# One transformer layer with experts: spreads of the gate weights moved and paired, a shorter gate, 2 KB moves, the last deviations by a root

## The chip, the cores and the metric

The kernel runs on all 8 cores of one Trainium2 chip as one program; each core has its own data and the cores exchange nothing. The metric is the time of one execution in microseconds (us) on the slowest core. A core has five engines that run side by side and wait for each other by semaphores: PE (TensorE, matrix products into PSUM; PEld is its weight load), DVE (VectorE), ACT (ScalarE), POOL (GpSimd) and SP (SyncE, which here only issues transfers). Each engine works through its own queue in order.

## The reference

x is 4 x 1024 x 128. One layer of attention with 16 heads of 64 (causal), a residual and a layer norm without scale, then a mixture of experts on the normed rows and the same norm again. In short:

```
z = softmax(q k^T / 8, causal) / 8 @ v            # [b, h, s, d]
x1 = norm(x + z.reshape(b, s, h * d) @ proj)      # no transposition of heads back: a row of 1024 is 16 tokens of one head
scores = softmax(x1 @ gate_w.T)                   # 16 experts
w, i = top_k(scores, 2); combine[t, i] = w        # not renormalised
out = norm(x1 + sum_e combine[t, e] * (silu(x1 Wg_e) * (x1 Wu_e)) Wd_e + (silu(x1 Sg) * (x1 Su)) Sd)
```

norm(y) = (y - mean) / sqrt(var + 1e-5). All is float32.

## The kernel before, in words

A core takes one batch and 8 of the 16 heads, as four pairs; a pair gives 128 output rows (a row tile), so a core ends with 512 rows, 4 tiles, in two chunks of 256.

**Attention loop** (turns, two per query block of 128, one per head): scores on PE in three float32r products (high and low parts), the row maximum on DVE (L932), the exponential on ACT (L806), the scaling by the reciprocal row sum on POOL (L354), transposition on PE (L586), copies to SBUF by ACT and DVE, and the product with v (`weighted_values`, L606). Work for other stages is hung into fixed turns: the projections of the next pair, `project_out` of the pair before, the gate of the first chunk, the first gate and up products of the experts.

**Output projection of a pair** (`take_z` L819, `move_z` L287, `project_out` L618). ACT copies z from PSUM, sorted by the token's place in its row of 16; four moves (SBUF to SBUF, rows of 256 bytes at the target) bring it to `zs`, where for each of 8 pairs of tokens the 128 weights of PE lie side by side; then 8 products of 128 x 128 in float32 (16 records, two per product) give 128 rows. For the last pair SP issues two of the moves and ACT, behind its copy, the other two. `first_moments`, POOL's `deviation` (variance plus eps, then the power -0.5) and `first_norm` make x1; it is transposed (L624) and split by ACT (L823) and DVE (L960).

**Gate of a chunk** (`gate_logits`, `gates`): DVE adds the two parts of the logits, takes the row maximum, subtracts it; ACT takes the exponential (`gate_exp`); DVE sums, inverts, scales, takes the two largest (MAX8), their places, compares them with a row of numbers (hits), multiplies and adds: the weights of the 16 experts. PE transposes them (L639), ACT copies them to `cT` (L832).

**Experts of a chunk**: nine hidden tiles of 128 (tile 0 is the shared expert, 1 to 8 hold two experts each). `gate_up` (L474) is six products of 256 columns per tile; ACT takes `silu` (L849), DVE multiplies (`gated`, L1034). `expert_weights` (L690) spreads the two experts' weights over 128 partitions by a product with a 0/1 matrix into one of two PSUM banks in turn, DVE multiplies (`weighted`, L1041), and `down` (L707) adds the tile to both row tiles of the chunk. A spread waits until the product two before it is done. In the first chunk this follows the last attention product; in the second the last three routed tiles go first through row tile 2 and then through row tile 3.

**End of a chunk**: `add_rows` (L1047) adds x1, `last_moments` (L1052, L1054) takes mean and variance, POOL the deviation (L441, L444), DVE `last_norm` (L1058), and SP sends the tile out (L344), in the order of the tiles.

The order on each engine is written out by hand. `LATE_GATES` (L116) puts the second chunk's gate steps between its gated products. A wait by `at_least_apart` is an instruction of its own that counts a semaphore on. Every change of the function on ACT between exponential and silu costs a table load (`ACT_TABLE_LOAD`), which a small activation of `warm` brings about early.

Of the kernel before, what the change touches and what calls it, by code (L numbers as in the profile page):

```python
# [109 lines left out]
WEIGHT_RING = 2  # L110
# [5 lines left out]
LATE_GATES = [range(0, 5), range(5, 7), range(7, 8), range(8, 10), (), ()]  # L116
# [14 lines left out]
def layer(nc, d, out):  # L131
    with ExitStack() as ctx:
# [6 lines left out]
        def sem(name):  # L139
# [36 lines left out]
        zs = sb("zs", [P, HP, 2, DH])  # L176
# [15 lines left out]
        logit = sb("logit", [P, TT, NE])  # L192
        nmax = sb("nmax", [P, TT, 1])
        lg = sb("lg", [P, TT, NE])
        ex = sb("ex", [P, TT, NE])
        esum = sb("esum", [P, TT, 1])
        einv = sb("einv", [P, TT, 1])
        sc = sb("sc", [P, TT, NE])
        top = sb("top", [P, TT, 8])
# [45 lines left out]
            sem("res_done"), sem("stats2_done"), sem("var2_done"), sem("veps2_done"), sem("rstd2_done"), sem("ob_done"))  # L245
        stored = sem("stored")
# [32 lines left out]
        def weight_bank(c, k):  # L279

            return [ps_z[:, 0:CHUNK], [ps_s[:, 1, BANK:BANK + CHUNK], ps_m[:, 0:CHUNK]][c]][k % WEIGHT_RING]

# [3 lines left out]
        def move_z(engine, n, head, odd):  # L286
            engine.dma_start(zs[odd * DH:(odd + 1) * DH, :, head, :],  # L287
                             zt[n % 2][head * DH:(head + 1) * DH, odd]
                             .rearrange("p (q r) -> p q r", r=DH)).then_inc(z_moved, 16)

        with nc.Block() as block:
            @block.sync
            def _(sp):
# [36 lines left out]
                for n in range(NPAIR):  # L330


                    sp.wait_ge(z_done, (n + 1) * MT)
                    if n > 0:
                        sp.wait_ge(m_filled, M_OF["out", n - 1] + 1)
                    for head in range(2):
                        for odd in range(2 if n < NPAIR - 1 else 1):
                            move_z(sp, n, head, odd)
                    if n + 2 < NPAIR:
                        swap_heads(n + 2, 0)  # L340
                        swap_heads(n + 2, 1)
                for t in range(NPAIR):
                    sp.wait_ge(ob_done, t + 1)
                    sp.dma_start(out[t * P:(t + 1) * P, :], ob[:, t, :]).then_inc(stored, 16)  # L344
# [3 lines left out]
            def _(pool):  # L348
# [117 lines left out]
                for t in range(NPAIR):  # L466
                    deviation(1, t, t + 1, var2_done, t + 1, veps2_done, rstd2_done)

            @block.tensor
            def _(pe):  # L470
# [142 lines left out]
                def project_out(n):  # L613
                    pe.wait_ge(z_moved, (n + 1) * 64)
# [67 lines left out]
                def expert_weights(c, k):  # L682

                    if k == 1:
                        pe.wait_ge(m_freed, M_OF["wT", c] + 1)
                        pe.wait_ge(sel_steps, 2)
                    if c == 0 and k == 2:
                        pe.wait_ge(z_done, GROUPS)
                    at_least(pe, hid_done, c * ROUTED + max(k - WEIGHT_RING, 0))
                    nc.tensor.matmul(weight_bank(c, k), sel[:, HIDDEN[k], :], cT[:, c, :], start=True,  # L690
                                     stop=True).then_inc(b_done, 1)

                def down(c, k, tiles=range(TT)):
# [10 lines left out]
                    else:  # L704
                        pe.wait_ge(hid_done, c * ROUTED + k)
# [9 lines left out]
                for turn in range(LAST_TURN):  # L715
# [16 lines left out]
                for k in range(EARLY + len(FFN_TURNS), NT):  # L732
                    gate_up(k)
                    expert_weights(0, k - NT + 3)
                for k in range(2):
                    down(0, k)
                    expert_weights(0, k + 3)
                shared(("out", NPAIR - 1))
                for k in range(2, NT - 2):
                    if k < ROUTED - 2:  # L740
                        expert_weights(0, k + 3)
                    down(0, k)
                shared(("xT", NPAIR - 1))
                for k in range(NT - 2, NT):
# [7 lines left out]
                for k in range(1, 3):  # L752
                    expert_weights(1, k)
                for k in range(UNROUTED + 1, NT):
                    gate_up(NT + k)
                for k in range(3, 5):
                    expert_weights(1, k)
                for k in range(5):
                    down(1, k)
                    if k + 5 < NT:  # L760
                        expert_weights(1, k + 5)
# [24 lines left out]
            def _(act):  # L786
# [23 lines left out]
                def take_z(gm):  # L810
# [3 lines left out]
                    if m == 0:  # L814
                        at_least(act, z_moved, (n - 1) * 64)
                    rows = 2 * P // H
                    dst = zt[n % 2][:, :, :].rearrange("p o (q i) -> p o q i", q=HP)[:, :, :, m * rows:(m + 1) * rows]
                    src = ps_z[:, 0:2 * P].rearrange("p (i q o) -> p o q i", q=HP, o=2)
# [76 lines left out]
                for head in range(2):  # L895
                    move_z(act, NPAIR - 1, head, 1)
                for k in range(6, NT):
# [8 lines left out]
                for k in range(UNROUTED, NT):  # L906
                    silu(NT + k)

            @block.vector
            def _(dve):  # L910
# [52 lines left out]
                GATE = 9  # L963

                def gate_logits(c):
# [3 lines left out]
                    nc.vector.tensor_reduce(logit[:, :, :], parts, AX.X, ALU.add).then_inc(m_freed, 1)  # L969
                    dve.wait_ge(m_freed, M_OF["logits", c] + 1)  # L970
                    nc.vector.tensor_reduce(nmax[:, :, 0], logit[:, :, :], AX.X, ALU.max).then_inc(gate_steps, 1)
                    dve.wait_ge(gate_steps, c * GATE + 1)
                    nc.vector.tensor_tensor(lg[:, :, :], logit[:, :, :], nmax[:, :, :].to_broadcast([P, TT, NE]),
                                            ALU.subtract).then_inc(lg_done, 1)

                GATE_PARTS = 10

                def gates(c, part):

                    if part == 0:  # L980
                        dve.wait_ge(ex_done, c + 1)
                        nc.vector.tensor_reduce(esum[:, :, 0], ex[:, :, :], AX.X, ALU.add).then_inc(gate_steps, 1)
                    elif part == 1:
                        dve.wait_ge(gate_steps, c * GATE + 2)
                        nc.vector.reciprocal(einv[:, :, :], esum[:, :, :]).then_inc(gate_steps, 1)
                    elif part == 2:
                        dve.wait_ge(gate_steps, c * GATE + 3)
                        nc.vector.tensor_tensor(sc[:, :, :], ex[:, :, :], einv[:, :, :].to_broadcast([P, TT, NE]),
                                                ALU.mult).then_inc(gate_steps, 1)
                    elif part == 3:  # L990
                        at_least_apart(dve, gate_steps, c * GATE + 4, passed_dve)
                        for t in range(TT):
                            last = nc.vector.max(top[:, t, :], sc[:, t, :])
                        last.then_inc(gate_steps, 1)
                    elif part == 4:
                        at_least_apart(dve, gate_steps, c * GATE + 5, passed_dve)
                        for t in range(TT):
                            last = nc.vector.max_index(topi[:, t, :], top[:, t, :], sc[:, t, :])
                        last.then_inc(gate_steps, 1)
                    elif part == 5:  # L1000
# [193 lines left out]
```

## Time and profile before

| | |
|---|---|
| median of 3 runs | 182.94 us (182.08 to 183.43) |
| the profiled execution | 181.71 us; span of its slowest core (0) 180.1 us, others 178.0 to 180.0 |
| PE, PEld busy on core 0 | 162.0 us (90%), 118.9 us (66%) |
| DVE, ACT, POOL busy | 121.2 (67%), 104.6 (58%), 82.6 (46%) |
| DMA | 13.13 MB in 15323 packets, 9280 of them under 512 bytes |

The span reaches from the first to the last instruction of a core; 1.61 us of the profiled execution lie around it. Busy shares are averages over stages with different limits. A row of the timeline gives the start, the length and in brackets the engine's idle time before it with the one who ended it; PE's neighbouring records overlap, as products are pipelined. The granted clock of 1.00 is 2.4 GHz, 0.50 is 1.2 GHz.

### The profile page before, as it was taken

How to read it: one execution, taken by the hardware profiler on the slowest of the kernel's cores; microseconds unless marked ns; L12 is line 12 of the kernel's file. 1: busy time of each engine (PE TensorE's matmuls, PEld its weight loads, DVE VectorE, ACT ScalarE, POOL GpSimd, SP SyncE). 2: the span in 40 equal slices, each digit the busy share in tenths (PEclk: the TensorE clock that was granted, in tenths of full speed). 3: DMA queues.
4: the chain of work that ended last, by engine and by line, in shares of the span. 5: the costliest groups of instructions: out<-in, count | busy, mean ns of one | idle time of the engine just before them, and what ended most of it. 6: DMA issues, size and time to landing. Idle time of an engine off the chain costs nothing.

```text
span 180.1 us, 5382 instructions; the slowest of 8 cores (178.0 to 180.1 us)
## 1 busy us (share of the span) xinstructions
PE 162.0 (90%) x1668; PEld 118.9 (66%) x1668; DVE 121.2 (67%) x316; ACT 104.6 (58%) x250; POOL 82.6 (46%) x126
## 2 busy tenths in 40 slices
PE   5679998999999899999989999999999996898790
PEld 2346576667567766765776666678677785797690
DVE  1488978886747688574778858576884615448853
ACT  3543488785758478665846866585698805026200
POOL 7499334443725345422443578979677000100303
PEclk9999999999999999999999999999999998799998
DMA  5849983203608000370720018040000004000000
GB/s 106 232 95 233 275 303 85 71 0 78 159 13 206 21 4 0 63 177 0 172 69 0 4 36 197 5 118 5 0 4 0 4 14 102 2 0 4 18 15 29
DMA packets 15323, 13.13 MB, mean 73 GB/s; under 512 B 9280, under 2 KB 11200, under 8 KB 15296
## 3 DMA queue, kind: packets, MB, share of 16 engines
q1 hardware_dynamic: 13952, 12.27, 27.4%
q10 hardware_dynamic: 1344, 0.53, 1.1%
q8 instruction: 14, 0.23, 0.5%
q14 instruction: 13, 0.11, 0.2%
HBM read 4.14 MB, written 0.26 MB: 24 GB/s over the span
## 4 chain that ended last, share of the span: by engine, by line
PE 76%; issue 6%; DVE 5%; ACT 4%; DMA 3%; POOL 2%; ACTq 1%; SPq 1%; POOLq 0%; DVEq 0%
PE ps_z L606 20%; PE ps_t L586 12%; PE ps_s L554 10%; PE ps_m L474 9%; PE ps_s L532 6%; PE ps_m L618 5%; PE ps_s L474 4%; PE ps_t L707 3%; DMA raw<-w_v 3%; ACT probs L806 2%; PE ps_s L517 2%; PE ps_z L474 1%; DVE negmax L932 1%; DVE qk L916 1%; POOL split L393 1%
## 5 line engine op out<-in xcount | busy, mean ns | idle before, releaser
L354 POOL TENSOR_SCALAR probs<-probs,rinv 128x128 f32<-128x128 f32 (+7 forms) x64 | 47.6, 747 | 53.4 <-DVE rinv L938 53.4
L932 DVE TENSOR_REDUCE negmax<-ps_s 128x1 f32<-128x128 f32 (+7 forms) x64 | 48.2, 753 | 13.0 <-PE ps_s L517 12.8
L806 ACT ACTIVATE probs<-ps_s,negmax 128x128 f32<-128x128 f32 (+7 forms) x64 | 47.7, 745 | 6.0 <-DVE negmax L932 5.1
L606 PE MATMUL ps_z<-pt,v 128*64 128x256 f32 (+1 forms) x320 | 38.4, 368 | 0.5 <-DVE pt L783 0.4
L781 ACT COPY pt<-ps_t 128x384 f32<-128x384 f32 (+5 forms) x48 | 23.0, 479 | 24.7 <-PE ps_t L586 24.5
L783 DVE COPY pt<-ps_t 128x384 f32<-128x384 f32 (+5 forms) x48 | 26.5, 553 | 13.9 <-PE ps_t L586 13.9
L586 PEld LDWEIGHTS ps_t<-ident,probs 64*128 64x128 f32 x576 | 23.6, 139 | 9.4 <-issue 8.1
L586 PE MATMUL ps_t<-ident,probs 64*128 64x64 f32 x576 | 28.9, 229 | 0.1
L554 PE MATMUL ps_s<-kq 64*128 64x320 f32 (+3 forms) x96 | 26.0, 376 | 1.9 <-ACT probs L806 1.8
L606 PEld LDWEIGHTS ps_z<-pt,v 128*64 128x64 f32 x320 | 20.9, 136 | 10.1 <-issue 1.8
L554 PE MATMUL ps_s<-qk 64*128 64x320 f32 (+3 forms) x96 | 26.2, 379 | 0.4 <-ACT probs L806 0.2
L441 POOL TENSOR_TENSOR veps<-mv,epst 128x1 f32<-128x1 f32 x8 | 1.5, 190 | 34.6 <-DVE mv L950 17.5
L554 PEld LDWEIGHTS ps_s<-kq 64*128 64x128 f32 x96 | 15.1, 186 | 3.0 <-issue 2.7
L554 PEld LDWEIGHTS ps_s<-qk 64*128 64x128 f32 x96 | 15.1, 186 | 2.7 <-issue 2.5
L474 PE MATMUL ps_m<-split 128*128 128x512 f32 x48 | 15.3, 427 | 0.9 <-POOL split L395 0.6
L532 PE MATMUL ps_s<-qk 64*128 64x128 f32 (+3 forms) x96 | 13.5, 346 | 0.8 <-DVE qk L916 0.6
L517 PE MATMUL ps_s<-hide 64*128 64x128 bf16 (+1 forms) x128 | 13.4, 208 | 0.0
L938 DVE RECIPROCAL rinv<-rowsum 128x1 f32<-128x1 f32 x64 | 10.0, 156 | 4.4 <-ACT probs L806 3.7
L474 PE MATMUL ps_s<-xn,split 128*128 128x256 f32 x84 | 12.1, 290 | 0.8 <-DVE probs L1034 0.8
L806 ACT ACTIVATION_READ_ACCUMULATOR probs<-ps_s,negmax 128x1 f32 x64 | 12.8, 200 | 0.0
L532 PEld LDWEIGHTS ps_s<-qk 64*128 64x128 f32 x96 | 8.8, 186 | 5.1 <-issue 4.7
L474 PEld LDWEIGHTS ps_s<-xn,split 128*128 128x128 f32 x84 | 10.6, 188 | 1.7 <-issue 1.5
(133 smaller groups left out, 209.3 us busy)
## 6 DMA issues: line engine op xcount, KB each, us to landing
kq<-qk SPq DMA_DIRECT2D x8, 512.0 KB, 6.2
kq<-qk SPq DMA_DIRECT2D x8, 256.0 KB, 3.6
raw<-w_gate_up SPq DMA_DIRECT2D x2, 512.0 KB, 7.3
zs<-zt SPq DMA_DIRECT2D x8, 128.0 KB, 2.4
zs<-pt SPq DMA_DIRECT2D x6, 128.0 KB, 2.4
pw<-proj SPq DMA_DIRECT2D x1, 512.0 KB, 7.7
wd<-w_down SPq DMA_DIRECT2D x1, 512.0 KB, 6.3
raw<-w_qk SPq DMA_DIRECT2D x1, 384.0 KB, 6.6
```

The source lines that it names most:

```text
L354: nc.gpsimd.tensor_scalar(row, row, rinv[:, h, g % RING:g % RING + 1], SCALE, ALU.mult, ALU.mult).then_inc(probs_done, 1)
L474: last = nc.tensor.matmul(bank, a[x], b[y], start=i == 0, stop=i == 2 and not open_end)
L517: last = nc.tensor.matmul(tile[:, first:P], hide[rows, version, 0, :], hide[rows, version, 1, first:P], start=False, stop=version == 1)
L532: nc.tensor.matmul(score_tile(g, h), x[rows[h], 0, qt * P:(qt + 1) * P], y[rows[h], 1, 0:w], start=i == 0, stop=False)
L554: nc.tensor.matmul(score_tile(g, h)[:, keys[s]], source[s][rows[s], x, 0, qt * P:(qt + 1) * P], source[s][rows[s], y, 1, keys[s]], start=i ...
L586: last = nc.tensor.transpose(ps_t[:, half, at:at + DH], probs[rows, head, g % RING, kt * P:(kt + 1) * P], ident[rows, rows])
L606: last = nc.tensor.matmul(ps_z[h * DH:(h + 1) * DH, i0 * P:2 * P], v[:, kt, cols], pt[:, h, gm % 2, kt, i0:2, :].rearrange("p i q -> p (i ...
L781: nc.scalar.copy(dst, src).then_inc(evac_act, 1)
L783: nc.vector.tensor_copy(dst, src).then_inc(evac_dve, 1)
L806: nc.scalar.activation(probs[:, h, g % RING, 0:w], score_tile(g, h), ACT.Exp, bias=negmax[:, h, g % RING:g % RING + 1], accum_out=rowsum[: ...
L932: nc.vector.tensor_reduce(negmax[:, h, g % RING:g % RING + 1], score_tile(g, h), AX.X, ALU.max, negate=True).then_inc(max_done, 1)
L938: nc.vector.reciprocal(rinv[:, h, g % RING:g % RING + 1], rowsum[:, h, g % RING:g % RING + 1]).then_inc(rinv_done, 1)
```

## The change

- **Moves.** z is copied in the order of tokens, even and odd apart; two moves per pair instead of four bring 64 partitions of 4 KB to 128 partitions in rows of 2 KB (a partition of `zs` is then 2 d + odd, and `proj` is laid out on the host to match). `project_out` takes each eighth column of `zs` as its weights, a step of 32 bytes. For the last pair SP issues one move and ACT one.
- **First chunk.** Spreads 1 and 2 stand before the last attention product, in banks of their own; spreads 3 and 4 and `down` 0 to 3 with gate_up(7) before the last `project_out`, gate_up(8), spreads 6 to 8 and `down` 4 to 6 behind it. DVE's order follows; ACT takes silu(6) before its last copy of z.
- **Gate.** MAX8 runs on the logits; the two largest logits are subtracted and exponentiated with the row of 16, so search, cast and hits no longer wait for the exponential, and only two values per row are scaled. DVE's adding of row tile 0 moves ahead of the gate.
- **Second chunk.** Spreads and products go in pairs of 512 columns, four instead of eight, in two whole banks in turn.
- **Ends.** POOL norms row tiles 0 and 1 itself. For 2 and 3 ACT takes the root of variance plus eps (a table load ahead of it), DVE the reciprocal and the norm.

The core of the diff; of the lines taken out only those of small spots are shown, the others stand in the kernel above:

```
+BANK_READ = [0, 0, 0, 0, 1, 3, 4, 5]
+PAIRS = ROUTED // 2
-LATE_GATES = [range(0, 5), range(5, 7), range(7, 8), range(8, 10), (), ()]
+LATE_GATES = [range(0, 5), range(5, 7), range(7, 9), (), (), ()]
...
+        def weight_bank(k):
+            left, right = ps_s[:, 0, BANK:BANK + CHUNK], ps_s[:, 1, BANK:BANK + CHUNK]
+            low, first = ps_z[:, 0:CHUNK], ps_m[:, 0:CHUNK]
+            return [right, first, left, low, right, left, low, right][k - 1]
+        def pair_bank(p):
+            return [ps_m, ps_z][p % 2][:, :]
...
-        def move_z(engine, n, head, odd):
-            engine.dma_start(zs[odd * DH:(odd + 1) * DH, :, head, :],
-                             zt[n % 2][head * DH:(head + 1) * DH, odd]
-                             .rearrange("p (q r) -> p q r", r=DH)).then_inc(z_moved, 16)
+        def move_z(engine, n, head):
+            engine.dma_start(zs[:, head * HP * DH:(head + 1) * HP * DH], zt[n % 2][head * DH:(head + 1) * DH, :, :]).then_inc(z_moved, 16)
...
+                    for head in range(2 if n < NPAIR - 1 else 1):
+                        move_z(sp, n, head)
...
+                    sp.wait_ge(*((ob_early, t + 1) if t < TT else (ob_done, t - TT + 1)))
...
+                for t in range(TT):
                     deviation(1, t, t + 1, var2_done, t + 1, veps2_done, rstd2_done)
+                    at_least_apart(pool, rstd2_done, t + 1, passed_pool)
+                    nc.gpsimd.tensor_scalar(ob[:, t, :], res[:, t, :], mv[:, 1, t, 0:1], rstd[:, 1, t, 0:1],
+                                            ALU.subtract, ALU.mult).then_inc(ob_early, 1)
...
-                        last = nc.tensor.matmul(ps_m[:, 0:E], zs[:, q].rearrange("p h r -> p (h r)"), pw[:, q, :],
+                        last = nc.tensor.matmul(ps_m[:, 0:E], zs[:, q:HP * P:HP], pw[:, q, :],
...
+                def expert_weights(k):
                     if k == 1:
+                        pe.wait_ge(m_freed, M_OF["wT", 0] + 1)
                         pe.wait_ge(sel_steps, 2)
+                    elif k == 3:
+                        pe.wait_ge(su_done, 7)
+                    elif k == 4:
                         pe.wait_ge(z_done, GROUPS)
+                    else:
+                        at_least(pe, hid_done, BANK_READ[k - 1])
+                    nc.tensor.matmul(weight_bank(k), sel[:, HIDDEN[k], :], cT[:, 0, :], start=True,
                                      stop=True).then_inc(b_done, 1)
+                def weights_of_two(p):
+                    if p == 1:
+                        pe.wait_ge(m_freed, M_OF["wT", 1] + 1)
+                    pe.wait_ge(hid_done, ROUTED + max(p - 2, 0))
+                    for i in range(2):
+                        last = nc.tensor.matmul(pair_bank(p)[:, i * CHUNK:(i + 1) * CHUNK],
+                                                sel[:, HIDDEN[2 * p - 1 + i], :], cT[:, 1, :], start=True, stop=True)
+                    last.then_inc(b_done, 1)
...
+                        pe.wait_ge(hid_done, k if c == 0 else ROUTED + (k + 1) // 2)
...
+                expert_weights(1)
+                expert_weights(2)
                 for part in range(V_PARTS[-1]):
                     weighted_values(GROUPS - 1, part)
+                down(0, 0)
+                expert_weights(3)
+                expert_weights(4)
+                down(0, 1)
+                down(0, 2)
+                gate_up(7)
+                down(0, 3)
+                expert_weights(5)
                 shared(("out", NPAIR - 1))
+                gate_up(8)
+                for k in range(4, 7):
+                    expert_weights(k + 2)
                     down(0, k)
                 shared(("xT", NPAIR - 1))
+                for k in range(7, NT):
                     down(0, k)
                 shared(("logits", 1))
...
                 gate_up(NT + UNROUTED)
+                for p in range(1, 3):
+                    weights_of_two(p)
+                    gate_up(NT + UNROUTED + p)
+                down(1, 0)
+                for p in range(1, 3):
+                    weights_of_two(p + 2)
+                    down(1, 2 * p - 1)
+                    down(1, 2 * p)
...
+                    dst = zt[n % 2][:, :, m * P:(m + 1) * P]
+                    src = ps_z[:, 0:2 * P].rearrange("p (i o) -> p o i", o=2)
...
+                silu(6)
                 take_z(GROUPS - 1)
                 act.wait_ge(z_done, GROUPS)
                 act.wait_ge(m_filled, M_OF["out", NPAIR - 2] + 1)
+                move_z(act, NPAIR - 1, 1)
+                for k in range(7, NT):
...
+                nc.scalar.activation(warm[:, :], zeros[:, 0:2], ACT.Sqrt)
+                for t in range(TT, NPAIR):
+                    act.wait_ge(var2_done, t + 1)
+                    nc.scalar.activation(veps[:, 1, t, :], mv[:, 1, t, 1:2], ACT.Sqrt,
+                                         bias=epst[:, 0, :]).then_inc(root_done, 1)
...
+                    nc.vector.tensor_reduce(logit, parts, AX.X, ALU.add).then_inc(m_freed, 1)
+                    at_least_apart(dve, m_freed, M_OF["logits", c] + 1, passed_dve)
+                    for t in range(TT):
+                        last = nc.vector.max(top[:, t, :], logit[:, t, :])
+                    last.then_inc(gate_steps, 1)
                     dve.wait_ge(gate_steps, c * GATE + 1)
+                    nc.vector.tensor_tensor(lg[:, :, :], ranked[:, :, 0:NE + 2],
+                                            top[:, :, 0:1].to_broadcast([P, TT, NE + 2]),
                                             ALU.subtract).then_inc(lg_done, 1)
...
+                def weighted(k):
+                    at_least_apart(dve, su_done, k + 1, passed_dve)
+                    dve.wait_ge(b_done, k)
+                    nc.vector.tensor_tensor(hid[0][:, HIDDEN[k], :], hid[0][:, HIDDEN[k], :], weight_bank(k),
                                             ALU.mult).then_inc(hid_done, 1)
+                def weighted_two(p):
+                    at_least_apart(dve, su_done, NT + 2 * p + 1, passed_dve)
+                    dve.wait_ge(b_done, ROUTED + p)
+                    both = hid[1][:, HIDDEN[2 * p - 1]:HIDDEN[2 * p] + 1, :].rearrange("p j t -> p (j t)")
+                    nc.vector.tensor_tensor(both, both, pair_bank(p), ALU.mult).then_inc(hid_done, 1)
...
+                for k in range(2, 7):
                     gated(k)
+                for k in range(1, 5):
+                    weighted(k)
+                gated(7)
+                weighted(5)
                 first_moments(NPAIR - 1)
+                gated(8)
+                weighted(6)
                 first_norm(NPAIR - 1)
+                weighted(7)
+                weighted(8)
                 rows_lo(NPAIR - 1)
+                add_rows(0)
                 gate_logits(1)
+                add_rows(1)
                 for k in range(UNROUTED):
                     for part in LATE_GATES[k]:
                         gates(1, part)
                     gated(NT + k)
                     if k >= UNROUTED - TT:
                         last_moments(k - UNROUTED + TT)
+                for p in range(1, PAIRS + 1):
+                    if UNROUTED + p - 1 < NT:
+                        gated(NT + UNROUTED + p - 1)
+                    weighted_two(p)
                 for t in range(TT, NPAIR):
                     add_rows(t)
                     last_moments(t)
                 for t in range(TT, NPAIR):
+                    dve.wait_ge(root_done, t - TT + 1)
+                    nc.vector.reciprocal(rstd[:, 1, t, :], veps[:, 1, t, :]).then_inc(inverse_done, 1)
+                    at_least_apart(dve, inverse_done, t - TT + 1, passed_dve)
+                    nc.vector.tensor_scalar(ob[:, t, :], res[:, t, :], mv[:, 1, t, 0:1], rstd[:, 1, t, 0:1],
+                                            ALU.subtract, ALU.mult).then_inc(ob_done, 1)
...
-        "proj": a["L0_attn_proj"].reshape(HP, P, E).transpose(1, 0, 2),
+        "proj": a["L0_attn_proj"].reshape(HP, 2, DH, E).transpose(2, 1, 0, 3).reshape(P, HP, E),
```

## Rows read from the trace of the kernel before

**Rows 1.** The page, part 4: shares of the chain that ended last, by engine.
```profile
PE 76%; issue 6%; DVE 5%; ACT 4%; DMA 3%; POOL 2%; ACTq 1%; SPq 1%; POOLq 0%; DVEq 0%
```

**Rows 2.** Windows, core 0: us, busy by engine, PEclk, DMA share, GB/s.
```profile
100.00:120.00 20.00, 19.59 (x239) 13.84 (x235) 13.79 (x39) 13.49 (x37) 14.76 (x21) 1.00 0.32 74
...
152.50:153.50 1.00, 1.00 (x7) 1.00 (x7) 0.00 (x0) 0.00 (x0) 0.00 (x0) 0.50 0.00 0
```

**Rows 3.** The cores: span, mean granted TensorE clock.
```profile
core 0: 180.1 us, clock 0.987
...
core 3: 179.4 us, clock 0.996
```

**Rows 4.** Timeline, core 0: start, us, instruction of its last output projection.
```profile
151.30 3.45 PE L618 MATMUL ps_m<-pw,zs 128*128 128x128 f32 x16
```

**Rows 5.** Timeline, core 3, around the last moves: [idle before <-releaser].
```profile
147.29 0.37 ACT L819 COPY pt<-ps_z 128x256 f32<-128x256 f32 x1 [2.48 <-PE ps_z L606]
...
147.80 1.42 ACTq L287 DMA_DIRECT2D zs<-pt  x2
...
149.86 0.75 DVE L1034 TENSOR_TENSOR raw<-bv,ps_s 128x256 f32<-128x256 f32 x2 [4.50 <-ACT bv L849]
...
151.09 0.36 PE L690 MATMUL ps_s<-cT,sel 128*128 128x256 f32 x1 [1.60 <-DVE raw L1041]
...
152.10 2.02 PE L618 MATMUL ps_m<-pw,zs 128*128 128x128 f32 x16
```

**Rows 6.** Timeline, core 3: norm and transposition of the last row tile.
```profile
156.46 0.35 DVE L954 TENSOR_SCALAR x<-x1pre,mv,rstd 128x128 f32<-128x128 f32 x1
...
157.90 0.27 PE L624 MATMUL ps_m<-ident,x 128*128 128x128 f32 x1
```

**Rows 7.** Core 3: timeline, second chunk; a group by form: busy us, mean ns.
```profile
159.50 3.10 PE L474 MATMUL ps_s<-xn,split 128*128 128x256 f32 x24
...
167.08 0.42 DVE L1034 TENSOR_TENSOR probs<-bv,ps_s 128x256 f32<-128x256 f32 x1
...
169.76 0.35 PE L690 MATMUL ps_z<-cT,sel 128*128 128x256 f32 x1 [1.13 <-DVE probs L1041]
...
172.33 2.40 PE L707 MATMUL ps_t<-wd,probs 128*128 128x128 f32 x20
...
L928 DVE TENSOR_TENSOR v<-ps_m,bv 128x512 f32<-128x512 f32 x4 | 2.7, 686 | 0.3 <-PE ps_m L474 0.3
```

**Rows 8.** Windows, core 3, over the last moves.
```profile
149.00:149.20 0.20, 0.20 (x4) 0.20 (x3) 0.00 (x0) 0.00 (x0) 0.00 (x0) 1.00 0.54 141
...
151.00:151.20 0.20, 0.11 (x1) 0.14 (x2) 0.20 (x2) 0.20 (x1) 0.00 (x0) 1.00 1.28 291
151.20:151.40 0.20, 0.20 (x2) 0.20 (x3) 0.20 (x2) 0.20 (x1) 0.00 (x0) 1.00 0.80 173
```

**Rows 9.** Timeline, core 3: gate steps of the second chunk.
```profile
161.91 0.26 DVE L993 MAX8 top<-sc 128x8 f32<-128x16 f32 x2
...
162.81 0.42 DVE L1034 TENSOR_TENSOR probs<-bv,ps_s 128x256 f32<-128x256 f32 x1
...
163.37 1.76 PE L474 MATMUL ps_s<-xn,split 128*128 128x256 f32 x12 [0.77 <-DVE probs L1034]
...
165.23 0.38 PE L639 MATMUL ps_m<-ident,cc 128*32 128x128 f32 x2
```

**Rows 10.** Core 3: timeline of the end; a DVE group by form.
```profile
175.79 0.18 DVE L1054 BATCH_NORM_AGGREGATE mv<-stats 128x2 f32<-128x6 f32 x1
...
177.16 0.35 DVE L1058 TENSOR_SCALAR x1pre<-x_rows,mv,rstd 128x128 f32<-128x128 f32 x1 [0.64 <-POOL rstd L444]
...
L938 DVE RECIPROCAL rinv<-rowsum 128x1 f32<-128x1 f32 x64 | 10.0, 156 | 4.4 <-ACT probs L806 3.7
```

**Rows 11.** Core 3, ACT's groups by form.
```profile
L819 ACT COPY zt<-ps_z 128x256 f32<-128x256 f32 x8 | 3.0, 373 | 4.5 <-PE ps_z L606 4.3
...
L781 ACT COPY pt<-ps_t 128x256 f32<-128x256 f32 x4 | 1.5, 373 | 2.2 <-PE ps_t L586 2.0
```

More of the change, by code:

```diff
@@ L961, in rows_lo @@
                                             ALU.subtract).then_inc(m_freed, 1)
-                GATE = 9
+                GATE = 8
                 def gate_logits(c):
@@ L974, in gate_logits @@
                                             ALU.subtract).then_inc(lg_done, 1)
-                GATE_PARTS = 10
+                GATE_PARTS = 9
                 def gates(c, part):
                     if part == 0:
-                        dve.wait_ge(ex_done, c + 1)
-                        nc.vector.tensor_reduce(esum[:, :, 0], ex[:, :, :], AX.X, ALU.add).then_inc(gate_steps, 1)
+                        at_least_apart(dve, gate_steps, c * GATE + 1, passed_dve)
+                        for t in range(TT):
+                            last = nc.vector.max_index(topi[:, t, :], top[:, t, :], logit[:, t, :])
+                        last.then_inc(gate_steps, 1)
@@ L983, in gates @@
                     elif part == 1:
                         dve.wait_ge(gate_steps, c * GATE + 2)
-                        nc.vector.reciprocal(einv[:, :, :], esum[:, :, :]).then_inc(gate_steps, 1)
+                        nc.vector.tensor_copy(topf[:, :, :], topi[:, :, :]).then_inc(gate_steps, 1)
                     elif part == 2:
                         dve.wait_ge(gate_steps, c * GATE + 3)
[L988 to L1000, printed above, removed]
-                        dve.wait_ge(gate_steps, c * GATE + 6)
-                        nc.vector.tensor_copy(topf[:, :, :], topi[:, :, :]).then_inc(gate_steps, 1)
-                    elif part == 6:
-                        dve.wait_ge(gate_steps, c * GATE + 7)
@@ L1010, in gates @@
                         last.then_inc(gate_steps, 1)
+                    elif part == 3:
+                        dve.wait_ge(ex_done, c + 1)
+                        nc.vector.tensor_reduce(esum[:, :, 0], ex[:, :, 0:NE], AX.X, ALU.add).then_inc(gate_steps, 1)
+                    elif part == 4:
+                        dve.wait_ge(gate_steps, c * GATE + 5)
+                        nc.vector.reciprocal(einv[:, :, :], esum[:, :, :]).then_inc(gate_steps, 1)
+                    elif part == 5:
+                        dve.wait_ge(gate_steps, c * GATE + 6)
+                        nc.vector.tensor_tensor(share[:, :, :], ex[:, :, NE:NE + 2],
+                                                einv[:, :, :].to_broadcast([P, TT, 2]), ALU.mult).then_inc(gate_steps, 1)
+                    elif part == 6:
+                        dve.wait_ge(gate_steps, c * GATE + 7)
+                        for i in range(2):
+                            last = nc.vector.tensor_tensor(won[:, :, i, :], hit[:, :, i, :],
+                                                           share[:, :, i:i + 1].to_broadcast([P, TT, NE]), ALU.mult)
+                        last.then_inc(gate_steps, 1)
                     elif part == 7:
                         dve.wait_ge(gate_steps, c * GATE + 8)
[L1013 to L1018 removed]
                         nc.vector.tensor_tensor(comb[:, :, :], won[:, :, 0, :], won[:, :, 1, :], ALU.add)
@@ L1135, in _ @@
                         last_moments(k - UNROUTED + TT)
-                for k in range(1, NT):
-                    if UNROUTED + k - 1 < NT:
-                        gated(NT + UNROUTED + k - 1)
-                    if k <= TT:
-                        last_norm(k - 1)
-                    weighted(1, k)
+                for p in range(1, PAIRS + 1):
+                    if UNROUTED + p - 1 < NT:
+                        gated(NT + UNROUTED + p - 1)
+                    weighted_two(p)
                 for t in range(TT, NPAIR):
```

88 lines of the change are left out of this document (9 added, 79 removed).

## The prediction

> **What bounds the kernel now.** I read the page's chain of waits first: TensorE (PE) carries 76% of the chain that ended last, and no other engine more than 5% [rows 1]. The stretches of the span show where this share is tight and where it isn't. In the attention loop PE is busy 19.59 of 20 us at a granted clock of 1.00 [rows 2], so whatever the change takes from VectorE (DVE), ScalarE (ACT), GpSimd (POOL) or SP there is hidden by PE, and whatever it adds to PE there is paid in full. The last 35 us are different: chains of small steps across engines, in which PE stands still. Then I compared the cores. The slowest, core 0, has a span of 180.1 us; core 3 has 179.4 at a higher mean clock [rows 3]. Core 0's last output projection took 3.45 us [rows 4] and core 3's 2.02 [rows 5], with core 0's clock at 0.50, the 1.2 GHz level, behind an idle PE [rows 2]. So 1.43 us of core 0 is clock, and core 3, which never fell, is the core that stays slowest if core 0's drop goes. I work on core 3 from here on.
>
> Its tail has three stalls. One, 151.09: PE idle 1.60 us for a DVE product, which sat behind a gated product that waited 4.50 us for ACT, which was issuing two moves for 1.42 us [rows 5]. Two: first_norm ended at 156.81, yet the transposition it releases began at 157.90, because other work stood before it in PE's queue [rows 6]. Three, 169.76: PE idle 1.13 us for a product of the ring of two weight banks [rows 7].
>
> **The change part by part.** (a) *First chunk's spread and the last moves.* Two spreads go ahead of the last attention product, the rest and gate_up(7) behind it. I price by rows with the same shapes: a two-tile down product is four records of 0.12 (2.40 / 20), 0.48; a gate_up six of 0.129 (3.10 / 24), 0.78; a spread 0.13, one such record [rows 7]. When the z copy starts at 147.29 [rows 5], PE has five of those steps before the last output projection: four downs, one gate_up, three spreads, 4 x 0.48 + 0.78 + 0.39 = 3.1, so PE is there at about 150.3. DVE isn't late: gated(6) no longer waits for ACT's issues, since silu(6) now precedes the z copy. ACT issues one move instead of two, SP one instead of two. The moves now decide: first bytes at 149.1, last in 151.2 to 151.4, for 0.52 MB, at 291 GB/s only in the end [rows 8]. If both queues run at that rate from the start, they land at 150.9; if nothing changes, at 151.4. I take 151.15 and start the projection at 151.25 instead of 152.10 [rows 5]: gain 0.85, ends 0.6 and 1.15. The spread ahead of the attention product costs nothing, as PE idles there for DVE; with that cover gone, 0.26.
>
> (b) *Projection to logits.* x1's normalisation chain is untouched. What stood in PE's queue ahead of the transposition is now gate_up(8), three spreads and three downs, 0.78 + 0.39 + 1.44 = 2.6, as long as the chain from projection to norm, 156.81 - 154.12 = 2.7. So the transposition should start about when the norm ends instead of 1.1 later [rows 6]; weighted(6) to (8) then sit close behind it on DVE, ahead of rows_lo, which costs some back. I take 0.8, ends 0.3 and 1.0.
>
> (c) *Gate steps.* Second chunk: the row maximum is replaced by two MAX8 (0.26 together [rows 9]) behind a counted wait, 0.1 longer before the exponential. Index search, cast and hits move into the time in which ACT loads its table. But PE never waited for them: its 0.77 us end with the first gated product at 162.81 to 163.23, and that hangs on ACT [rows 9]. Behind it gated(10) now comes after the share and both wins, some 0.3 later, and gate_up(14) needs it. So no gain: the transposition of the weights at 165.23 comes 0.2 later, ends 0 and 0.5. In the loop one gate step less is hidden by PE.
>
> (d) *Second chunk.* Four paired products (686 ns each by a 128 x 512 product from PSUM [rows 7]) replace eight single ones of 256 columns, 0.42 each like a gated product, and the first two norms leave DVE for POOL, 2 x 0.35. From gated(15) at 167.08 [rows 7] DVE needs 3 x 0.42 + 4 x 0.69 = 4.0, PE 1.55 for two gate_ups, 1.04 for eight spreads, 4.3 for nine downs. Both fit without the 1.13 us stall: gain 1.1, ends 0.5 (half the stall comes back, as a pair needs two products) and 1.5 (PE's smaller gaps close too). POOL's norms are off the path: outputs 0 and 1 leave some 9 us before the end, and SP queues them in the same order.
>
> (e) *The root.* Between the last aggregate's end, 175.97, and the last norm, 177.16, lie 1.19 us with POOL's two steps [rows 10]. Now DVE does reciprocal, norm, reciprocal, norm: 0.16 + 0.35 + 0.16 [rows 10] and three hand-offs of about 0.1 before the last norm, 0.95. The ACT root of one column has no row; under any ACT copy here (0.37 for 256 columns [rows 11]) it hides behind the first of these norms. Its table load runs while ACT is idle. Gain 0.25, ends 0 and 0.5.
>
> (f) *2 KB rows in the loop.* SP is freed of two issues per pair; behind them are the head swaps, for which nobody waits at this point. The z copy reads PSUM 8 bytes apart instead of 64; at 64 it already takes as long as a packed one, 373 against 373 ns [rows 11]. So nothing. But the projection now reads its weights, zs, 32 bytes apart, 16 loads in each of four projections, three of them in the full loop. No row has PE read with a step. A gain is excluded: column counts are the same. Ends: nothing, and four times what a slow projection cost here, 4 x 1.43 = 5.7 [rows 4, 5]. I take nothing, by the nearest row of a stepped read, ACT's [rows 11], knowing that it is another engine and memory.
>
> The Trainium skill, "SBUF — State Buffer", section "Door 1: The DMA port swizzle", says that SBUF has 16-byte lines, that a read needs two hits in a line for full rate, and that fp32 may step by four elements for free; here the step is eight, so by this each load pays. If each load doubled, from the 107 ns that the Trainium skill, "TensorE: Matmul & The Clock Gate", section "LDWEIGHTS (loading the stationary operand)", gives for 128 columns, the sum would be 64 x 0.107 = 6.8 us worse; this is an estimate from the pages, and no row here shows it.
>
> **Sum.** 0.85 + 0.8 - 0.2 + 1.1 + 0.25 = 2.8, so core 3 goes from 179.4 to 176.6 [rows 3]; core 0 gains 1.43 more and ends below that. The span falls 180.1 to 176.6, 3.5 us. The profiled execution took 181.71, 1.61 around its span; it becomes 178.2. The median of the runs is 1.23 above the profiled one, and I keep that: 182.94 - 3.5 = **179.4**. With all low ends (gain 0.9) 181.3, with all high ends (4.15) 178.1.
>
> **Rivals.** *Stepped weights load slowly.* Place: L618, loop and tail. For: a projection runs at 0.126 per product [rows 5], so a load longer than that can't hide. Against: only the ACT row. Price up to 5.7: 185.1. It decides the sign from 3.5 / 64 = 55 ns per load on. The rule for it is that of the Trainium skill, "SBUF — State Buffer", section "Door 1: The DMA port swizzle". *The moves take over.* PE waits for z until 152.1 as before and its idle time drops the clock also on the slowest core: 0.85 lost, 1.43 paid, 181.7. For: PE is early by a microsecond in my own schedule, and core 0 fell after a similar gap. Against: core 3 did not. *The pairs stall.* Part (d) gives nothing: 180.5. *The root does nothing*: 0.25, within the range.
>
> **Numbers.** Forecast 0.50, stepped weights 0.25, pairs 0.13, moves 0.12. The change is within noise when it moves the time by less than 1%, 181.1 to 184.8. Faster: 0.44 of the forecast, 0.10 of the pairs, 0.03 of the moves, 0.01 of mild stepping, 0.58. Same: 0.06 + 0.03 + 0.08 + 0.06 = 0.23. Slower: 0.18 + 0.01 = 0.19. The forecast's own range is 178.1 to 181.3; up to 184.6 it also holds the pairs, the moves and the milder half of the stepping, and 177.8 leaves a little for runs below.
>
> **What would show it.** Right: L618's four groups of 16 stay at 2.02 us; the last starts near 151.3 on core 3 less its shift in the loop; no PE clock of 0.50 after 150; the transposition within 0.2 of first_norm's end; no PE gap over 0.5 between the second chunk's downs; last aggregate to last norm under 1.0. Wrong: weight loads well over 191 ns, or a loop that ends later than before; a projection that waits for the moves; a DVE pair that PE waits for.

## The result, and the profile after

The changed kernel takes 187.93 us (median of 4 runs, 186.32 to 188.70) against 182.51 us of the kernel before (4 runs beside it, 181.97 to 183.43): ratio 1.028, 95% interval 1.019 to 1.037. The forecast was 179.4. The profiled execution took 186.32 us, with spans of 183.8 to 185.1 us.

The place is found by grouping rows, not by reading along. Core 3, groups by form: the line of the output projection, now L625. Columns as in [rows 7]: busy us, mean ns of one, idle time before.

```profile
L625 PE MATMUL ps_m<-pw,zs 128*128 128x128 f32 x64 | 16.4, 414 | 2.3 <-DMA zs<-pt 1.6 <-DVE qk L942 0.7
L625 PEld LDWEIGHTS ps_m<-pw,zs 128*128 128x128 f32 x64 | 15.6, 335 | 2.8 <-issue 2.7
```

Before, the same two groups on core 3 were:

```profile
L618 PE MATMUL ps_m<-pw,zs 128*128 128x128 f32 x64 | 8.1, 280 | 0.7 <-DVE qk L916 0.7
L618 PEld LDWEIGHTS ps_m<-pw,zs 128*128 128x128 f32 x64 | 7.4, 191 | 1.2 <-issue 1.1
```

The chain of core 3 shows that nothing covers this; all four projections lie on it:

```profile
60.58 4.16 PE ps_m L625 x16
...
95.23 4.05 PE ps_m L625 x16
...
128.57 4.01 PE ps_m L625 x16
...
158.15 4.06 PE ps_m L625 x16
```

Each had 1.98 to 2.03 us there before. The tail of core 3, by start, length and idle time before:

```profile
149.91 3.46 PE L613 MATMUL ps_z<-pt,v 128*64 128x256 f32 x32
...
153.46 0.37 ACT L840 COPY pt<-ps_z 128x256 f32<-128x256 f32 x1 [1.96 <-PE ps_z L613]
...
153.97 0.60 ACTq L294 DMA_DIRECT2D zs<-pt  x1
...
158.15 4.06 PE L625 MATMUL ps_m<-pw,zs 128*128 128x128 f32 x16 [1.62 <-DMA zs<-pt]
...
166.41 0.59 PE L639 MATMUL ps_m<-gs,xn 128*128 128x32 f32 x4
...
172.42 0.38 PE L646 MATMUL ps_m<-ident,cc 128*32 128x128 f32 x2
...
177.38 2.84 PE L727 MATMUL ps_t<-wd,probs 128*128 128x128 f32 x24
...
182.29 0.34 DVE L1173 TENSOR_SCALAR x1pre<-x_rows,mv,rstd 128x128 f32<-128x128 f32 x1 [0.15 <-DVE rstd L1171]
```

The last attention product starts at 149.91 instead of 143.73. Single cores scatter here (142.25 to 143.73 before); the mean over the eight goes from 143.02 to 149.24, 6.2 us for three projections in the loop. From there on the changed kernel is quicker in every stretch but the projection itself. Set against [rows 5, 7, 9, 10], with the logits of before at 159.07:

| stretch, core 3 | before | after | e1_old_moves |
|---|---|---|---|
| copy of z to last projection | 4.81 | 4.69 | 4.80 |
| projection to second chunk's logits | 6.97 | 8.26 | 6.22 |
| logits to transposition of the weights | 6.16 | 6.01 | 6.00 |
| transposition to end of the last down | 9.50 | 7.80 | 7.81 |
| last down to start of the last norm | 2.43 | 2.07 | 2.07 |

Without the slow projection (8.26 - 2.04 = 6.22) the stretches give back 3.1 us, and in e1_old_moves (below) 3.0; the step costs 6.2 + 2.0 = 8.2. The difference, 5.1 to 5.2, is nearly the 5.4 us between the medians. On core 4, the slowest, the stretch from projection to logits is 8.51, 0.25 more than on core 3, and on cores 0, 2 and 5 it is 8.93 to 8.95; their granted clock is told of at the end.

### The profile page after: what moved, and what is told of

The parts are those of the page before. It is cut to its first block, busy times and chain, and to the rows that moved or that the text cites. A ratio compares the mean times of both kernels' runs of the same rounds, so it can differ in the third digit from the quotient of the medians.

```text
span 185.1 us, 5354 instructions; the slowest of 8 cores (183.8 to 185.1 us)
## 1 busy us (share of the span) xinstructions
PE 168.2 (91%) x1668; PEld 125.5 (68%) x1668; DVE 120.1 (65%) x310; ACT 106.8 (58%) x254; POOL 82.5 (45%) x124
## 2 busy tenths in 40 slices
DMA packets 8026, 13.12 MB, mean 71 GB/s; under 512 B 960, under 2 KB 2880, under 8 KB 8000
## 4 chain that ended last, share of the span: by engine, by line
PE 77%; DMA 6%; issue 5%; DVE 4%; ACT 3%; POOL 2%; SPq 1%; DVEq 0%; ACTq 0%; POOLq 0%
PE ps_z L613 20%; PE ps_t L593 11%; PE ps_s L561 10%; PE ps_m L625 9%; PE ps_m L481 9%; PE ps_s L539 6%; PE ps_s L481 5%; DMA raw<-w_v 4%; PE ps_t L727 3%; ACT probs L828 2%; DMA zs<-pt 2%; PE ps_s L524 2%; PE ps_z L481 1%; DVE negmax L958 1%; DVE qk L942 1%
## 5 line engine op out<-in xcount | busy, mean ns | idle before, releaser
L625 PE MATMUL ps_m<-pw,zs 128*128 128x128 f32 x64 | 16.4, 416 | 2.3 <-DMA zs<-pt 1.6
L625 PEld LDWEIGHTS ps_m<-pw,zs 128*128 128x128 f32 x64 | 15.6, 335 | 2.8 <-issue 2.7
L561 PEld LDWEIGHTS ps_s<-qk 64*128 64x128 f32 x96 | 15.1, 186 | 2.6 <-issue 2.4
L481 PE MATMUL ps_s<-xn,split 128*128 128x256 f32 x84 | 12.6, 294 | 0.9 <-DVE probs L1058 0.9
```

The costliest lines, as they stand in the source:

```text
L481: last = nc.tensor.matmul(bank, a[x], b[y], start=i == 0, stop=i == 2 and not open_end)
L561: nc.tensor.matmul(score_tile(g, h)[:, keys[s]], source[s][rows[s], x, 0, qt * P:(qt + 1) * P], source[s][rows[s], y, 1, keys[s]], start=i ...
L625: last = nc.tensor.matmul(ps_m[:, 0:E], zs[:, q:HP * P:HP], pw[:, q, :], start=q == 0, stop=q == HP - 1)
```

## The experiments

Theory S: the step between the weights that the projection reads is the whole loss. Rivals: M, the 2 KB moves; O, another part, with the slow projections as a companion. The kernel of before was run again beside each group: 181.81, 182.40 and 182.03 us.

**e1_old_moves.** Moves, copy of z and layout of before; all else of the change stays.

```
-  engine.dma_start(zs[:, head * HP * DH:(head + 1) * HP * DH], zt[...][head * DH:(head + 1) * DH, :, :])
+  engine.dma_start(zs[odd * DH:(odd + 1) * DH, :, head, :], zt[...][head * DH:(head + 1) * DH, odd]...)
-  matmul(ps_m[:, 0:E], zs[:, q:HP * P:HP], pw[:, q, :], ...)
+  matmul(ps_m[:, 0:E], zs[:, q].rearrange("p h r -> p (h r)"), pw[:, q, :], ...)
```

> The changed kernel with the moves, the z copy and the weights' layout of before; every other part of the change stays. Theory S (the step between the weights that the output projection reads is the whole loss: 64 loads, pace 0.26 instead of 0.126 us, 8.2 us) and theory M (the 2 KB moves are the loss: they land late or hold other transfers up) both expect 187.9 - 8.2 = 179.7, range 179.2 to 180.4, and the projections back at 2.02 us. Theory O (the loss lies in another part, such as the gate steps or the new order, and the slow projections are only a companion) expects 184 or more. If S or M holds, the last projection's start minus the end of the loop also tells what part (a) is worth by itself.

178.58 us, ratio 0.983 (0.979 to 0.987). Its projections take 2.02 us again. The time lies under the range of S and M, 179.2 to 180.4. That range was reckoned from 182.51 us for the kernel of before; as a ratio it is 0.982 to 0.988, which holds this run. O falls: the rest of the change is a gain of 3.2 us, on a forecast of 3.5.

**e2_2k_packed.** The 2 KB moves, but weights side by side. These are the wrong columns of z, so the run tells the time and computes another result; the same goes for e3, e4 and e5.

```
-  zs[:, q:HP * P:HP]
+  zs[:, q * P:(q + 1) * P]
```

> The changed kernel with its 2 KB moves and its packed z copy, but each load of the output projection takes 128 columns side by side instead of every eighth, so it multiplies the wrong columns of z. S expects loads of 191 ns, projections of 2.02 us and 179.7, range 179.2 to 180.4, the same as with the moves of before. M expects no change from the changed kernel, 187.9, with projections that stay slow or start late.

177.89 us, ratio 0.980 (0.976 to 0.985), a little faster than S had it. Core 3's group by form:

```profile
L625 PEld LDWEIGHTS ps_m<-pw,zs 128*128 128x128 f32 x64 | 7.4, 192 | 2.8 <-issue 2.8
```

M falls: with the same moves the loss is gone, and only the step was taken out. Against e1_old_moves the moves themselves are worth nothing that these intervals show.

**e3_before_stepped.** The kernel of before with that one step and nothing else.

```
-  zs[:, q].rearrange("p h r -> p (h r)")
+  zs[:, :, :, :].rearrange("p q h r -> p (q h r)")[:, q:HP * P:HP]
```

> The kernel of before with one edit: the output projection takes every eighth column of z, which are the wrong ones; moves, z copy and everything else as before. S expects loads of 335 ns, projections of 4.2 us and before + 8.2 = 190.7, range 189.7 to 191.2. M expects before, 182.5. If the loss in the loop is partly hidden there, the sum comes out under 8.2.

189.98 us, ratio 1.045 (1.039 to 1.051): 8.2 us lost, as S had it.

```profile
L618 PEld LDWEIGHTS ps_m<-pw,zs 128*128 128x128 f32 x64 | 15.6, 334 | 1.2 <-issue 1.1
```

**e4_steps_2345 and e5_steps_1678.** One step per projection, so that one run gives four points.

```
-  zs[:, q:HP * P:HP]
+  zs[:, q:q + (P - 1) * step + 1:step]      # step = [2, 3, 4, 5][n], and [1, 6, 7, 8][n]
```

> The changed kernel with steps of 2, 3, 4 and 5 columns in its four projections instead of 8 (wrong columns of z). One look at the time of each projection's 16 products. If a load is at full rate as long as its step is at most four fp32 elements (the rule of the Trainium skill, SBUF - State Buffer, Door 1: The DMA port swizzle), the first three projections take 2.02 us and the fourth more. If the time grows with the step, they rise one after the other, to some 3 us at a step of 5 (halfway between 2.02 and 4.16). If any step costs the same, all four take 4.16.

> The changed kernel with steps of 1, 6, 7 and 8 columns in its four projections (wrong columns of z in all of them but the last). With steps of 2, 3, 4 and 5 a load took 197, 262, 330 and 314 ns. If the load pays for each 16 bytes that it touches, every step from 4 on costs the same: 192 ns at a step of 1, and 315 to 335 at 6, 7 and 8. If it pays for the bytes that it spans, 6 and 7 lie well above 314 and 8 above them, which the changed kernel's 335 at 8 already speaks against.

Loads of core 3 in the windows of the four projections, first steps 2, 3, 4, 5, then 1, 6, 7, 8 (the mean of one is the second number):

```profile
L626 PEld LDWEIGHTS ps_m<-pw,zs 128*128 128x128 f32 x16 | 2.0, 197 | 0.5 <-issue 0.5
L626 PEld LDWEIGHTS ps_m<-pw,zs 128*128 128x128 f32 x16 | 2.9, 262 | 0.4 <-issue 0.4
L626 PEld LDWEIGHTS ps_m<-pw,zs 128*128 128x128 f32 x16 | 3.8, 328 | 0.1
L626 PEld LDWEIGHTS ps_m<-pw,zs 128*128 128x128 f32 x16 | 3.6, 314 | 1.8 <-issue 1.8
```

```profile
L626 PEld LDWEIGHTS ps_m<-pw,zs 128*128 128x128 f32 x16 | 1.9, 191 | 0.5 <-issue 0.5
L626 PEld LDWEIGHTS ps_m<-pw,zs 128*128 128x128 f32 x16 | 3.6, 316 | 0.4 <-issue 0.4
L626 PEld LDWEIGHTS ps_m<-pw,zs 128*128 128x128 f32 x16 | 3.8, 325 | 0.1
L626 PEld LDWEIGHTS ps_m<-pw,zs 128*128 128x128 f32 x16 | 3.9, 335 | 1.8 <-issue 1.8
```

The four projections take 2.14, 3.04, 3.93 and 3.88 us, then 2.02, 3.90, 3.89 and 4.06; the whole kernels took 183.31 and 184.25 us, one run each. A step of two elements, 8 bytes, costs 6 ns a load; three cost half of the penalty; from four on, 16 bytes, it is nearly flat, 314 to 335. None of the three ways put down for the first run holds over its whole range; of the two for the second, the first does: from four elements on a load pays for each 16 bytes that it touches, and 315 to 335 ns was its figure. Below four the same count fits from two on: steps of two, three and four touch 64, 96 and 128 stretches of 16 bytes, and the load rises by 65 and 66 ns from one to the next. The Trainium skill, "SBUF — State Buffer", section "Door 1: The DMA port swizzle", asks for two hits per 16-byte line for full rate, and says of fp32 that four elements may be stepped for free. The first half agrees: a step of two has two hits per line, a step of four one. The second does not: at four a load takes 328 ns against 191. Why four is a little dearer than five and six was not followed up.

**e9_stepped_moving.** Weights side by side, the other operand stepped.

```
-  zs[:, q].rearrange("p h r -> p (h r)"), pw[:, q, :]        # pw is [P, HP, E]
+  zs[:, q].rearrange("p h r -> p (h r)"), pw[:, :, q]        # pw is [P, E, HP]
```

> e1_old_moves with the step on the other operand: the weights of the output projection lie side by side, and the projection's own matrix, the moving operand, lies in SBUF with its 8 parts interleaved, so that each product reads every eighth column of it, 32 bytes apart. If only the load of weights pays for a step, this is e1_old_moves: loads of 192 ns, projections of 2.02 us, ratio to before 0.983. If every read of TensorE pays 0.13 us per 128 columns, projections take 4.2 us and the ratio is 1.028.

186.46 us, ratio 1.026 (1.021 to 1.032). Core 3's groups:

```profile
L628 PE MATMUL ps_m<-pw,zs 128*128 128x128 f32 x64 | 15.8, 415 | 2.5 <-DMA zs<-pt 1.8 <-DVE qk L947 0.7
L628 PEld LDWEIGHTS ps_m<-pw,zs 128*128 128x128 f32 x64 | 13.2, 219 | 4.1 <-issue 2.9
```

It isn't the load as such: with loads side by side, a projection whose products read 128 stepped columns takes 3.94 us, against 2.02 packed and 4.06 with stepped weights. The 415 ns of a product does not tell the two cases apart, as it is 414 in the changed kernel too, where the products' own operand is packed; the loads do, 219 ns here against 335. Why they are 219 and not 191 was not followed up.

**e6_early_z.** e1_old_moves, with three quarters of the last pair's z moved when they are ready.

```
+  sp.wait_ge(z_done, (n + 1) * MT - last)                  # the last pair: its first three groups
+  move_z(sp, n, head, odd, slice(0, DH - LATE_ROWS if last else DH))
+  # last pair, after the last copy: SP and ACT two moves each of slice(DH - LATE_ROWS, DH)
-  pe.wait_ge(z_moved, (n + 1) * 64)
+  pe.wait_ge(z_moved, (n + 1 + n // (NPAIR - 1)) * 64)
```

> The changed kernel with the moves of before (as in e1_old_moves), except that three quarters of the last pair's z, which are ready some 10 us sooner, are moved then, and only the last attention product's quarter at the end, in 4 moves of 32 KB and runs of 64 bytes. In e1_old_moves core 3's moves were issued at 147.10, their bytes flowed from 148.3 to 150.7 and the projection began at 151.41, with PE idle for 1.75 us. If the flow goes by bytes, it takes 0.6 us instead of 2.4 and the projection starts as soon as PE is free, 149.7: 1.7 us less than e1_old_moves, ratio to before 0.974. If it goes by the number of runs, which stays at 2048, nothing is gained: 0.983. I take 0.977: about 1 us, since the second issue of each queue leaves 0.6 us after the first.

178.00 us, ratio 0.976 (0.971 to 0.980); 0.977 was forecast for it. It is the lowest ratio here, but its interval meets that of e1_old_moves, so the trace has to tell the two apart. On core 3 the copy of z begins at 145.55 and the projection at 149.49:

```profile
149.49 2.02 PE L634 MATMUL ps_m<-pw,zs 128*128 128x128 f32 x16 [0.89 <-DMA zs<-pt]
```

That is 3.94 instead of 4.80 us (3.73 to 4.07 over the eight cores), and PE's idle time is halved from 1.75. On core 3 the quarter needs 1.7 us of flow at 16 to 102 GB/s in windows of 0.4 us, where the whole needed 2.4 at up to 280. So runs of 64 bytes flowed more slowly here, and neither "by bytes" nor "by the number of runs" holds alone.

**e7_undo_pairs.** e1_old_moves with the second chunk's spreads and products one by one in two banks.

```
-  weights_of_two(p); gate_up(NT + UNROUTED + p) ...
+  late_weights(k) ... down(1, k); late_weights(k + 5)      # order of before
```

> e1_old_moves with the second chunk's products one at a time again, in the ring of two banks and in the order of before; the first two norms stay with POOL. If the pairs are what the second chunk gained (1.7 us between the transposition of the weights and the last down product in e1_old_moves), this gives back 1.0 to 1.7 us: ratio to before 0.989 to 0.992, and the idle time of PE before a spread, 1.13 us in the kernel of before, is there again. If POOL's norms or the order gained it, it stays at 0.983 to 0.985.

179.74 us, ratio 0.986 (0.980 to 0.991): by the total not told apart from e1_old_moves. The trace does it, core 3:

```profile
163.90 0.38 PE L652 MATMUL ps_m<-ident,cc 128*32 128x128 f32 x2
...
168.14 0.35 PE L713 MATMUL ps_z<-cT,sel 128*128 128x256 f32 x1 [1.00 <-DVE probs L1088]
...
170.74 2.39 PE L740 MATMUL ps_t<-wd,probs 128*128 128x128 f32 x20
```

The stretch is 9.23 us against 7.81 with pairs and 9.50 before, and the stall of 1.13 [rows 7] is back as 1.00. The pairs, with the order that goes with them, gain 1.42 us; the other 0.27 go with what stays, POOL's norms among it.

**e8_undo_root.** e1_old_moves with POOL's deviations for the last two tiles.

```
-  nc.scalar.activation(veps[...], mv[...], ACT.Sqrt, bias=epst[...]); nc.vector.reciprocal(rstd[...], veps[...])
+  deviation(1, t, t + 1, var2_done, t + 1, veps2_done, rstd2_done)      # POOL, t = 2, 3
```

> e1_old_moves with the deviations of the last two output tiles on POOL again, as for the first two. If the root is worth what was forecast, 0.25 us, the stretch from the last aggregate's end to the last norm's start is 1.19 us again instead of about 0.9, and the ratio rises from 0.983 to 0.984, which the time alone can't tell. If the root gains nothing, the stretch stays.

178.70 us, ratio 0.980 (0.975 to 0.986). Core 3, last aggregate and last norm:

```profile
172.86 0.18 DVE L1087 BATCH_NORM_AGGREGATE mv<-stats 128x2 f32<-128x6 f32 x1
...
174.22 0.35 DVE L1173 TENSOR_SCALAR x1pre<-x_rows,mv,rstd 128x128 f32<-128x128 f32 x1 [0.62 <-POOL rstd L451]
```

From the aggregate's end to the norm 1.18 us, as before (1.19); in e1_old_moves 0.82. The root gains 0.36, which the total can't show.

**e10_undo_gates.** e1_old_moves with the gate steps of before.

```
-  nc.vector.max(top[:, t, :], logit[:, t, :]) ...            # 8 steps, search ahead of the exponential
+  nc.vector.tensor_reduce(nmax[:, :, 0], logit[:, :, :], AX.X, ALU.max) ...      # 9 steps
```

> e1_old_moves with the gate steps of before. On core 3 the stretch from the second chunk's logits to the transposition of its weights was 6.16 us in the kernel of before and 6.00 in e1_old_moves. If the new gate steps gained that 0.16, it is 6.16 again and the ratio to before 0.984. If they cost 0.2, as forecast, and something else gained 0.36, it falls to 5.8 and the ratio to 0.982. The total can't tell these apart; the stretch can.

178.31 us, ratio 0.981 (0.977 to 0.986). Core 3:

```profile
156.96 0.59 PE L643 MATMUL ps_m<-gs,xn 128*128 128x32 f32 x4
...
163.11 0.38 PE L650 MATMUL ps_m<-ident,cc 128*32 128x128 f32 x2
```

6.15 us on every core, against 6.00 to 6.01 with the new steps. They gain 0.15 in this stretch. (The stretch before it, from projection to logits, is 6.32 to 6.35 instead of 6.22 here, for a reason that was not followed up.)

## Why the prediction was wrong

The step that failed is (f). "A gain is excluded" and the place (L618, in the loop and the tail) were right, and the pace (the time per record) rose by more than the 55 ns from which the sign was to turn; the value taken, nothing, was wrong. I took nothing by the row of ACT's stepped copy [rows 11], another engine reading another memory, and it says nothing of PE reading SBUF. The loads went from 191 to 335 ns and the pace from 0.126 to 0.26 us, 8.2 us in all. Nor is 0.126 the length from which a load stops hiding: the loads of before were already 191 ns long at that pace, so they overlap, and yet six ns more, at a step of two, made a projection 0.12 us longer (e4_steps_2345). The upper end, 5.7, was no bound either: it was the price of a projection at half the clock [rows 4], and nothing ties a stepped read to that. So the rival *stepped weights load slowly* had the mechanism, at 0.25 instead of the largest chance, and even its price of 185.1 lay 2.8 us under the result (187.93). The rule of the Trainium skill, "SBUF — State Buffer", section "Door 1: The DMA port swizzle", spoke against the change, and the trace bears out that a step of eight pays. The estimate of 6.8 us that I worked out with it and with the Trainium skill, "TensorE: Matmul & The Clock Gate", section "LDWEIGHTS (loading the stationary operand)", was too small as well: a record lost 0.13 us of pace, not 0.107, and a load of 128 columns took 191 ns in the trace before the change.

The other terms, by the stretches of e1_old_moves against before:

- (a), forecast 0.85, came out as 0.01. PE is free as early as worked out, 3.05 us behind the start of the copy of z (146.61 to 149.66; forecast 147.29 to 150.3), and then waits 1.75 us. I took the last bytes for the landing. In e1_old_moves the flow ends at about 150.8, and the projection starts at 151.41:

```profile
151.41 2.02 PE L628 MATMUL ps_m<-pw,zs 128*128 128x128 f32 x16 [1.75 <-DMA zs<-pt]
```

  Windows, columns as in [rows 8]:

```profile
150.40:150.80 0.40, 0.00 (x0) 0.00 (x0) 0.09 (x1) 0.00 (x0) 0.00 (x0) 1.00 0.79 174
150.80:151.20 0.40, 0.00 (x0) 0.00 (x0) 0.00 (x0) 0.00 (x0) 0.00 (x0) 1.00 0.01 1
151.20:151.60 0.40, 0.18 (x2) 0.22 (x2) 0.00 (x0) 0.00 (x0) 0.00 (x0) 1.00 0.00 0
```

  The same 0.6 to 0.7 us lie between [rows 8] and the start at 152.10 in [rows 5]. From ACT's issue to the projection it is 4.30 us before and 4.29 here, and on all eight cores 4.30 to 4.33 before and 4.27 to 4.31 here. So I read it that the kernel before already began its projection about when the moves landed, and that its work for PE only happened to last as long; no idle time shows this wait before. So the rival *the moves take over* was true in its first half. e6_early_z, which gains 0.86 by shorter moves alone, shows that they bind.
- (b), forecast 0.8: 0.75. The transposition (156.46) follows the end of first_norm (156.12) by 0.34 us instead of 1.09.
- (c), forecast a loss of 0.2: a gain of 0.15, by e10_undo_gates. The sign was wrong. The gate and up products wait 0.1 us longer, as charged, but the transposition behind them did hang on the gate steps, which I had denied: before it began 0.15 us behind the last of them (165.08), and in e1_old_moves that step is done 0.43 us ahead of it, so it follows 1.59 instead of 1.86 us behind the start of those products.
- (d), forecast 1.1: 1.69, of which the pairs are 1.42. More than the stall went, and what else went is not told apart.
- (e), forecast 0.25: 0.36.

The sum, 2.8 forecast and 3.0 in the stretches, came out near by luck: (a) missed by 0.84 to one side and (c), (d) and (e) together by 1.05 to the other. As for the signs named: in e1_old_moves no core falls to a clock of 0.50 between 150 and the end of its last down product (all fall behind it, when PE has no more to do), so core 0's 1.43 us, which core 2 had lost as well, are gone there; in the changed kernel five cores do, in the last projection, behind a PE idle for 1.6 us. In e1_old_moves PE idles longer, 1.75, and does not fall; in e9_stepped_moving, with the same 1.75 and a stepped projection behind it, five cores fall again. So the idle time alone does not decide it; what does stays open. Weight loads over 191 ns and a later loop were named as what would prove the forecast wrong, and did.

## What to carry to other kernels

Before a transfer is made coarser, look at who reads its target: here rows of 2 KB brought the last z 0.1 us sooner, and a step of 32 bytes in a TensorE operand cost 8.2 us, while one of 8 bytes would have been nearly free (2.14 us a projection against 2.02). Where no row of the trace shows an operation, a row of another engine and memory is no witness for it, and the price of another effect is no bound. And let a wait end at the event that releases it, not at the last byte in the windows.

## What the runs showed that I had not expected

- A stepped read hardly follows PE's clock. In the changed kernel core 4 stood at 0.50 for most of its last projection, and that took 4.16 us, against 4.06 on core 3 at 1.00; packed, it had been 3.45 against 2.02 [rows 4, 5]. Core 4, windows:

```profile
158.50:159.50 1.00, 1.00 (x6) 1.00 (x5) 0.00 (x0) 0.00 (x0) 0.00 (x0) 0.79 0.00 0
159.50:160.50 1.00, 1.00 (x6) 1.00 (x6) 0.00 (x0) 0.00 (x0) 0.00 (x0) 0.50 0.00 0
160.50:161.50 1.00, 1.00 (x6) 1.00 (x6) 0.00 (x0) 0.00 (x0) 0.00 (x0) 0.50 0.00 0
```

  The lower clock is paid behind the projection: from its start to the logits it is 8.93 to 8.95 us on cores 0, 2 and 5, whose clock stays at 0.50 for 1.3 us and more beyond its end, against 8.26 to 8.27 on cores 3, 6 and 7, which never fell there.

- Half the packets, 8026 instead of 15323, brought the last z only 0.1 us sooner: on core 3 from the issue on ACT to the projection 4.18 us with rows of 2 KB, 4.29 with rows of 256 bytes (4.12 to 4.18 and 4.27 to 4.31 over the eight cores).
